# Cross attention with 8 heads: maxima split for both key tiles at once, low value halves summed by TensorE, values and first queries prepared beside the gathers

**Profiler page.** How to read it: one execution, slowest core, us unless ns; L and a number is a source line. 1 busy time by engine, 2 the same in 40 slices (tenths; PEclk the granted TensorE clock), 3 DMA queues, 4 the chain that set the end, 5 groups by cost and what they waited for, 6 DMA issues and landing times.

```text
span 1483.8 us, 19555 instructions
## 1 busy us (share of the span) xinstructions
PE 948.8 (64%) x6532; PEld 638.4 (43%) x6532; DVE 1032.2 (70%) x2123; ACT 491.7 (33%) x881; POOL 685.8 (46%) x753
## 2 busy tenths in 40 slices
PE   1201275876506999920355655669897799796698
PEld 1100144655503666610122322524454598786355
DVE  6998987999503666634699998655556797796432
ACT  2310241000201444400266656322222465564321
POOL 3941614875371333355378878600002353453743
PEclk9655578998557999975555555579998799797799
DMA  9230110110022444354211110300000000000000
GB/s 360 76 99 0 43 43 15 43 43 1 0 103 78 137 149 147 107 187 104 79 30 35 32 31 17 108 0 1 1 1 1 0 1 2 1 1 1 0 29 29
DMA packets 53392, 79.23 MB, mean 53 GB/s; under 512 B 6096, under 2 KB 39760, under 8 KB 52784
## 3 DMA queue, kind: packets, MB, share of 16 engines
q1 hardware_dynamic: 44176, 62.32, 13.2%
q0 software_dynamic: 3504, 10.56, 2.5%
q10 hardware_dynamic: 5616, 5.11, 1.0%
HBM read 56.08 MB, written 24.05 MB: 54 GB/s over the span
## 4 chain that ended last, share of the span: by engine, by line
DVE 38%; PE 37%; POOL 10%; issue 7%; DMA 3%; ACT 3%; SPq 0%; DVEq 0%; POOLq 0%; ACTq 0%
PE bank L1111 7%; DVE work L1354 4%; PE bank L2300 4%; PE bank L1133 3%; PE bank L1690 2%; DVE work L1369 2%; POOL work L676 2%; POOL expert_rows L1027 2%; DVE work L1905 2%; PE bank L1699 2%; PE bank L247 2%; DVE work L418 2%; PE bank L287 2%; DVE work L555 2%; DVE stats L209 2%
## 5 line engine op out<-in xcount | busy, mean ns | idle before, releaser
L1439 ACT ACTIVATE work<-bank 128x512 f32<-128x512 f32 x128 | 71.8, 600 | 160.2 <-PE bank L1479 157.6
L1032 POOL TENSOR_TENSOR wq<-stg,wq 128x512 bf16<-128x512 f32 x39 | 60.2, 1542 | 130.0 <-ACT wq L1079 130.0
L1111 PE MATMUL bank<-work,stg 128*128 x468 | 110.0, 386 | 0.7 <-issue 0.7
L1458 PE MATMUL bank<-work 48*128 48x256 bf16 x256 | 38.9, 403 | 99.5 <-DMA work<-query_halves 69.7
L1354 DVE TENSOR_REDUCE work<-bank 128x2 f32<-128x512 f32 x128 | 82.1, 683 | 22.2 <-PE bank L1458 21.2
L972 DVE COPY stg<-bank 128x512 bf16<-128x512 bf16 x39 | 16.6, 425 | 109.2 <-PE bank L1097 109.2
L234 POOL TENSOR_TENSOR rstd<-veps,nhalf 128x4 f32<-128x4 f32 x32 | 32.9, 1077 | 126.4 <-DVE veps L228 126.4
L1823 POOL TENSOR_TENSOR work<-work,a_c 128x512 f32<-128x512 f32 x64 | 65.9, 1045 | 45.3 <-DVE a_c L1908 45.0
L676 POOL TENSOR_TENSOR work<-ctxT 128x256 f32<-128x256 f32 x128 | 74.9, 613 | 25.3 <-PE bank L767 25.0
L247 PE MATMUL bank<-ident,xn 128*128 128x128 f32 x160 | 35.7, 408 | 67.7 <-DVE xn L237 67.7
L2138 PE MATMUL bank<-work 128*128 128x17 f32 x512 | 69.3, 269 | 12.6 <-ACT work L2035 12.6
(11 more groups left out here) (324 smaller groups left out, 2720.0 us busy)
## 6 DMA issues: line engine op xcount, KB each, us to landing
stg<-in_experts SPq DMA_DIRECT2D x24, 512.0 KB, 3.6
xT<-in_keys SPq DMA_DIRECT2D x16, 512.0 KB, 4.1
expert_rows<-work SPq DMA_DIRECT2D x1, 4992.0 KB, 32.0
xT<-expert_rows SPq DMA_DIRECT2D x39, 128.0 KB, 2.0
expert_outs<-xn ACTq DMA_DIRECT2D x39, 128.0 KB, 1.8
key_halves<-xT SPq DMA_DIRECT2D x16, 256.0 KB, 4.3
work<-key_halves SPq DMA_DIRECT2D x16, 256.0 KB, 5.9
query_halves<-work SPq DMA_DIRECT2D x48, 64.0 KB
```

Source lines behind the costliest of these rows:

```text
L1111: last = nc.tensor.matmul(bank[1 + 2 * (j % 2) + u][:, :], m4_xg[j % 3][:, (a * CK + c) * P:(a * CK + c + 1) * P], w[:, o:o + I1], start=c ...
L1439: nc.scalar.activation(a2_p[n % 4], bank[2 + hh][:, :], ACT.Exp).then_inc(a2_exp, 1)
```

**Starting point.**

| | before |
|---|---|
| median of 3 runs | 1485.12 us |
| the profiled execution, its own time | 1485.55 us |
| its span | 1483.8 us |
| VectorE (DVE) busy | 1032.2 us, 70% of the span |
| TensorE (PE) busy | 948.8 us, 64% |
| GpSimd (POOL) busy | 685.8 us, 46% |
| ScalarE (ACT) busy | 491.7 us, 33% |

**Reference program.**

```python
x = x + jnp.tanh(g_ffn[1]) * _L1_ffn_ref(_layernorm(x, axis=-1), gate_w, w1, w2, w3)
x = x + jnp.tanh(g_xattn[2]) * _L2_xattn_ref(_layernorm(x, axis=-1), ctx_2048, ctx_2048, gamma)

# _L2_xattn_ref: q (16, 128, 256), k and v (16, 128, 256), 8 heads, dq = dv = 16, Lq = Lk = 256
qk = jnp.einsum('bhdq,bhdl->bhql', qh, kh) * scale
sm = jax.nn.softmax(qk, axis=-1)
ret = jnp.einsum('bhql,bhdl->bhdq', sm, vh)
ret = gamma * ret.reshape(B, Dv, Lq)
```

**Change tried.**

- The maxima of a batch are split in one piece: three copies and two subtractions of 128x16 in place of six and four of 128x8; the order of the rows is put right by the DMA that reads them back. The copy of the turned rows (`rows_out`) moves from VectorE to ScalarE.
- The value tile of a head has 16 high columns, a column of ones and 16 low columns. TensorE adds the product with the low columns onto the first 16 columns of the same accumulator: three matmuls in place of two per piece. VectorE divides the result once per batch, straight from PSUM.
- The values of all 16 batches have tiles of their own: ScalarE makes the high halves at the end of the expert stage, VectorE the low halves, between the gathered batches. GpSimd made both in the attention.
- Of the low halves of the exponentials, that of each batch's last head moves from GpSimd to VectorE.
- Statistics and roots go by groups of four batches. The first two queries follow the first group. The last eight gathered batches are added in the steps 0 to 7 of the attention, one in each.
- The lag from scores to shifted scores goes from 6 to 7 steps; the load of the next stage's expert weights (`m2_pool_load`) comes behind the gathers, and that of the last stage's weights behind the attention, as its tile holds values.

```diff
+        def returned(dve, b):
+            dve.wait_ge(m4_back[b % NGAT], 32 * (b // NGAT + 1))
+            g1, g2 = m4_gat[b % NGAT]
+            vt.add(nc.vector.scalar_tensor_tensor(xb(b), g1, r2[2][:, b:b + 1], xb(b), ALU.mult, ALU.add))
+            dve.wait_ge(dve_step, vt.now())
+            nc.vector.scalar_tensor_tensor(xb(b), g2, r2[3][:, b:b + 1], xb(b), ALU.mult, ALU.add).then_inc(m4_fin, 1)
+            dve.wait_ge(m4_fin, b + 1)
+            vt.add(token_stats(b))
+            if b % GB == GB - 1:
...
         def attn2_pool(pool):
-            ln_root(pool, 4)
-            pool.wait_ge(x_done[4], X_DONES[4])
-            m2_pool_load(pool)
...
+            for b in range(GB + 2):
+                bring_back(pool, b)
...
+            root(0)
             for b in range(2):
+                bring_back(pool, GB + 2 + b)
                 low_queries(b)
-            vals(0)
+            for b in range(2 * GB, 3 * GB):
+                bring_back(pool, b)
+            root(1)
+            for b in range(3 * GB, B):
+                bring_back(pool, b)
+            root(2)
+            m2_pool_load(pool)
...
             def terms(b):
                 src = a2_nmax[b % 2]
                 for m in range(3):
-                    for u in range(2):
-                        last = nc.vector.tensor_copy(out[:, m, u], view(src)[:, u])
+                    out = a2_mt[b % 2][:, m * 2 * H2:(m + 1) * 2 * H2]
+                    last = nc.vector.tensor_copy(out, src)
                     if m < 2:
                         step(last)
-                        for u in range(2):
-                            last = nc.vector.tensor_tensor(view(a2_left)[:, u], view(src)[:, u], out[:, m, u],
-                                                           ALU.subtract)
-                        step(last)
+                        step(nc.vector.tensor_tensor(a2_left, src, out, ALU.subtract))
                         src = a2_left
...
+            def low(b):
+                n = b * H2 + H2 - 1
+                dve.wait_ge(a2_hi, n + 1)
+                p = a2_ps[n % 8]
+                nc.vector.tensor_tensor(p[:, 2 * C:4 * C], a2_p[n % 4], p[:, 0:2 * C], ALU.subtract).then_inc(a2_lod, 1)
...
-                nc.vector.tensor_copy(num, o[:, :, :, 0:HD2])
-                step(nc.vector.reciprocal(rs, o[:, :, :, HD2]))
-                vt.add(nc.vector.tensor_tensor(num, num, o[:, :, :, HD2 + 1:A2W], ALU.add))
-                dve.wait_ge(dve_step, vt.now())
+                step(nc.vector.reciprocal(rs, o[:, :, :, HD2]))
                 for c in range(CK):
-                    last = nc.vector.tensor_tensor(on[:, c, at * 4:at * 4 + 4], num[:, c],
-                                                   rs[:, c].unsqueeze(2).to_broadcast([P, 4, HD2]), ALU.mult)
+                    last = nc.vector.tensor_tensor(on[:, c], o[:, c, :, 0:HD2],
+                                                   rs[:, c].unsqueeze(2).to_broadcast([P, H2, HD2]), ALU.mult)
...
+            for b in range(GB):
+                returned(dve, b)
+                low_values(b + 2)
+            for b in range(GB, GB + 2):
+                returned(dve, b)
+                low_values(b + 2)
             for b in range(2):
                 queries(b)
+                returned(dve, GB + 2 + b)
+                low_values(GB + 4 + b)
...
+                if k < 2 * GB:
+                    returned(dve, 2 * GB + k)
+                    if 2 * GB + 2 + k < B:
+                        low_values(2 * GB + 2 + k)
...
                 for c in range(CK):
-                    at = (c * 4 + h % 4) * A2W
+                    at = (c * H2 + h) * A2V
                     for lc in range(CK):
-                        for part in range(2):
-                            w = A2W if part == 0 else HD2 + 1
+                        for part, v0, w in ((0, 0, A2V), (0, A2V, HD2), (1, 0, A2V)):
```

More of the change, by code:

```diff
@@ L85, in now @@
         return self.done if self.trip is None else self.trip * self.per + (self.done + self.k)
-X_DONES = {1: NG * 2 + 1, 2: NG * 2 + 1, 3: NG * 2 + 1, 4: 2, 5: B + 1, 6: NG * 2 + 1, 7: B + 1, 8: NG * 2 + 1}
+X_DONES = {1: NG * 2 + 1, 2: NG * 2 + 1, 3: NG * 2 + 1, 5: B + 1, 6: NG * 2 + 1, 7: B + 1, 8: NG * 2 + 1}
 WC = 5760
@@ L189, in program @@
         XT_AT = {1: 0, 2: 9, 3: 14, 4: 23, 6: 32, 7: 41, 8: 46}
-        x_done = {s: sem(f"x_done{s}") for s in STAGES}
+        x_done = {s: sem(f"x_done{s}") for s in STAGES if s != 4}
         gates_ready = sem("gates_ready")
@@ L202, in program @@
         vt, at_, pt = Tally(dve_step), Tally(act_step), Tally(pool_step)
-        STATS_DONE = {2: NG, 3: NG, 4: NG, 5: NG, 6: NG - 1, 7: NG}
+        STATS_DONE = {2: NG, 3: NG, 5: NG, 6: NG - 1, 7: NG}
         def token_stats(b):
@@ L230, in ln_root, with group_root @@
         def ln_root(pool, n):
-            pool.wait_ge(var_ready, n + 1)
+            pool.wait_ge(var_ready, n + 1 if n < 4 else n + NG)
             for g in range(NG):
-                at = slice(g * GB, (g + 1) * GB)
-                nc.gpsimd.tensor_tensor(rstd[:, at], veps[:, at], nhalf[:, at], ALU.pow).then_inc(rstd_ready, 1)
+                group_root(g)
+        def group_root(g):
+            at = slice(g * GB, (g + 1) * GB)
+            nc.gpsimd.tensor_tensor(rstd[:, at], veps[:, at], nhalf[:, at], ALU.pow).then_inc(rstd_ready, 1)
         def normalise(p, g, b, out):
@@ L952, in m1_vector @@
             n = 3
-            prime(dve, x_done[4])
             ln_stats(dve, n)
@@ L1001, in m1_vector @@
                     a2_keys_low(dve, j // 2 - 2)
[L1002 to L1005, removed]
-                dve.wait_ge(dve_step, vt.now())
[L1007 to L1012, removed]
+        def returned(dve, b):
[7 more added lines that the diff above has]
+            if b % GB == GB - 1:
+                dve.wait_ge(dve_step, vt.now())
+                for t in range(b + 1 - GB, b + 1):
+                    last = nc.vector.bn_aggr(mv[:, t, :], stats[:, t, :])
+                vt.add(last)
+                dve.wait_ge(dve_step, vt.now())
+                at = slice(b + 1 - GB, b + 1)
+                nc.vector.tensor_scalar(veps[:, at], mv[:, at, 1], EPS, None, ALU.add).then_inc(var_ready, 1)
         def m1_pool(pool):
@@ L1034, in m1_pool, with bring_back @@
                 pool.wait_ge(m4_out[n], 16 * ((NB1 - 1 - n) // 2 + 1))
[L1035 to L1041, removed]
+        def bring_back(pool, b):
+            if b >= NGAT:
+                pool.wait_ge(m4_fin, b - NGAT + 1)
+            for k in range(2):
+                nc.gpsimd.indirect_dma_start(m4_gat[b % NGAT][k], None, dram["yslots"],
+                                             bass.IndirectOffsetOnAxis(m4_idx[k][:, b:b + 1], 0)).then_inc(
+                                                 m4_back[b % NGAT], 16)
         def m1_scalar(act):
@@ L1171, in m1_sync @@
                 a2_keys_out(sp, b)
-        A2V = HD2
+        A2V = HD2 + 1
         A2W = 2 * HD2 + 1
-        A2L = 6
+        A2L = 7
         QP = H2 // 2
@@ L1184, in program @@
         a2_p = [c5(2 * C) for _ in range(4)]
-        a2_v = [c5(CK * H2 * A2W, BF16).rearrange("p (k h v) -> p k h v", k=CK, v=A2W) for _ in range(2)]
         a2_on = [c5(C) for _ in range(2)]
         a2_qf = [c5(C) for _ in range(2)]
-        a2_num = c5(P)
+        a2_qhl = [c5(2 * C, BF16) for _ in range(2)]
         a2_mt = [c5(P, BF16) for _ in range(2)]
         a2_mT = [c5(P, BF16) for _ in range(2)]
-        c5l = carver(work[:, 0:2816], 2816)
+        VW = CK * H2 * A2W // 2
+        a2_v = [(wa[:, b * VW:(b + 1) * VW] if b < B - 1 else c5(VW)).bitcast(BF16).rearrange(
+            "p (k h v) -> p k h v", k=CK, v=A2W) for b in range(B)]
+        c5l = c5
         a2_nmax = [c5l(2 * H2) for _ in range(2)]
         a2_left = c5l(2 * H2)
-        a2_rs = c5l(H2)
+        a2_rs = c5l(CK * H2)
         a2_rq = c5l(B)
         a2_gate = c5l(1)
-        a2_qhl = [c5l(2 * C, BF16) for _ in range(2)]
         a2_ps = [(xn[:, n // 2, (n % 2) * 2 * C:(n % 2 + 1) * 2 * C] if n < 4 else
@@ L1215, in program @@
         a2_hi, a2_lo = sem("a2_hi"), sem("a2_lo")
-        a2_vready = sem("a2_vready")
+        a2_lod = sem("a2_lod")
+        a2_vh, a2_vready = sem("a2_vh"), sem("a2_vready")
         a2_pv = sem("a2_pv")
@@ L1263, in a2_queries_in @@
         def a2_queries_in(sp, b):
-            sp.wait_ge(a2_ql, b + 1)
+            sp.wait_ge(a2_ql, b + 2)
             if b >= 2:
@@ L1284, in a2_maxima_in, with a2_low_of @@
                 at = u * 64 + A2T
-                sp.dma_start(a2_qst[b % 4][at:at + 3, :],
-                             dram["qmax"][b % 2].rearrange("(u m a) q -> u m (a q)", u=2, m=3)[u]).then_inc(
+                sp.dma_start(a2_qst[b % 4][at:at + 3, :].rearrange("p (t q) -> p t q", q=C),
+                             dram["qmax"][b % 2].rearrange("(m t u c) q -> u m t (c q)", m=3, t=QP, u=2)[u]).then_inc(
                                  a2_min[b % 2], 16)
```

(150 more changed lines are left out.)

5 lines of the change are left out of this document (removed).

**Predicted.** VectorE was taken to bound the attention; 32 us from 14 later batches plus 9 us from the start, the tail unchanged, made 41 us saved, so 1444 us, range 1424 to 1462.

**Effect.** Faster: a run takes 2.3% less time than it did.

The changed kernel takes 1451.66 us, the median of 4 runs (1448.12 to 1453.97), beside 1486.28 us for the kernel before: a ratio of 0.9766, with a 95% interval of 0.9738 to 0.9794, or 34.6 us less. The profiled execution has a span of 1451.8 us; before it was 1483.8.

The account below looks back on a forecast made before the run.

Parts of the forecast that it names:

- What bounds: In a steady attention batch, VectorE was taken as the bound, busy 13.15 of 13.60 us.
- VectorE's work per batch: In a steady attention batch, VectorE's savings less one added low half were to give 11.0 us.
- The split: Splitting a batch's maxima on VectorE: ten instructions of about 0.39 us become five, saving some 1.5 us.
- The division: Dividing a batch's result on VectorE: four products, two copies and two adds become two wider products, saving some 1.7 us.
- The added low half: One low half more on VectorE per batch, priced like a maximum at 0.68 us.
- I take 11.3 us: Steady batch length with VectorE and TensorE overlapping imperfectly: 11.3 us, saving 2.3 us in each of 14 batches, 32 us.
- The start with the first two batches: From first gather through two batches: first scores 28 us earlier, about 19 us given back, 9 us left.
- The collision of the loads with the small transfers: At the attention's start, weight loads collide with small transfers of queries and maxima, costing some 3 us.
- the eight late batches: Eight gathered batches return as about 2 us of VectorE each inside the first two attention batches, 16 us.
- More value matmuls: TensorE gets half as many value matmuls again: plus 1.3 us a batch, to 9.1 us.
- The tail: The stretch behind the last scores was expected to stay as it is.
- The forecast's way to a slower kernel: VectorE's low half and TensorE's value block block each other through in-order lists: batch 15 us, kernel about 1500; slower 0.05.

**Why the prediction was right in sign and range, and which step missed.**

The forecast was 1444 us (1424 to 1462), 41 us gained; measured were 1451.66 us and 34.6 gained. That the total came so close is in good part luck: the batches were forecast 20 us too good and the start 12 us too bad. The main cause of the measured outcome is that both parts of the change act. The attention starts before the gathers end, and at the first maxima of its third batch the changed kernel is 21.0 us ahead; in the fourteen batches behind, which fell from 13.60 to 12.62 us each as VectorE's busy time in one fell from 13.15 to 10.26, it gains 12.0 more up to the last scores. With the early start alone undone the kernel took 1461.91 us, so about 10 to 13 of the 34.6 us hang on it. That kernel was still 9.6 us ahead at its third batch; which part of the change gives these was not run apart.

- **What bounds: right for the kernel before, in part for the reason.** VectorE bound the batch; with GpSimd's passes cut to an eighth of their columns there, which leaves out part of the computation, a batch took 10.60 us in place of 13.60. But 3.0 of its 13.15 busy us were waits for GpSimd, not work.
- **VectorE's work per batch: 10.26 us measured.** The forecast's 11.0 takes the savings off 13.60 us, the length of the batch; taken off VectorE's 13.15 busy us they make 10.5. That sum was close and its parts were not. The split was priced by count (ten instructions of about 0.39 us to five, 1.5 us saved). Done alone in the kernel before, it saved 0.2 us a batch and nothing clear in the total (0.9988, 0.9968 to 1.0008): 3.36 us for five instructions beside 3.57 for ten. In the changed kernel the split is shorter (from 799.51 to 801.34 us, 1.8 us) because GpSimd is idle when its first four links start. The division saved more than the 1.7 us priced: 3.49 us of VectorE's list (1.38 and 2.11) became 0.77. The added low half was priced at 0.68 us, and an instruction of it lasts 0.68 in the steady batch; the cast of the queries grew from 0.29 to 1.13 us, which the forecast did not have.
- **The step that failed: "I take 11.3 us" for a batch, 0.3 us for engines that do not overlap.** The batch takes 12.62 us, with VectorE idle for 2.36. The division and the transposes behind it now stand in the same step, and TensorE's list has the transposes ahead of the next scores: TensorE waits up to 2.38 us for the division, then VectorE 1.39 us for the scores. With the transposes moved behind those scores, and nothing else changed, a batch took 10.97 us and the kernel 1427.65, a ratio to before of 0.9620 (0.9603 to 0.9637). With GpSimd's passes cut short in its place a batch took 10.93 us and the kernel 1425.39 in one run. So either cost by itself, the place in the list or the waits for GpSimd, is more than the 1.3 us by which the batch missed; the saving of the fourteen batches was 12 us where 32 were forecast.
- **The start with the first two batches, 9 us expected: 21.0 measured.** The first scores came 36.3 us earlier (28 expected), and 15.3 were given back (19 expected). Some 6 of the 8 us by which the first scores beat the forecast are a transfer: the first batch's query halves took 9.86 us to land behind the request for the next stage's weights, and take 3.48 now that the loads come later; with the early start undone, and the loads again ahead of the first queries, they took 10.39. The collision of the loads with the small transfers thus moved to the third batch, and there its price of 3 us was too low: that batch's query halves took 10.45 us, and 1.59 with the loads asked for later, its first maxima then coming 9.0 us earlier. That leaves, by difference, about 6 us for the eight late batches priced at 16. Asked for later, the loads slowed the maxima's way through DRAM in the sixth batch instead, which took 17.1 us in place of 12.6, and that kernel's ratio, 0.9732 (0.9706 to 0.9758), overlaps the changed kernel's 0.9766 (0.9738 to 0.9794).
- **More value matmuls, plus 1.3 us of TensorE per batch expected.** They added 0.6 (43.3 to 52.7 us for the sixteen batches). TensorE's busy time in a batch rose from 7.77 to 8.14 us, not to the 9.1 forecast, and is not what holds the batch.
- **The tail, expected to stay, gave 1.7 us.** The forecast's way to a slower kernel was that VectorE's new low half and TensorE's longer value block hold each other up through the in-order lists. Lists did hold each other up, but through the division and the transposes; idle time rose by 1.91 us, two thirds of the 2.89 us by which VectorE's busy time per batch fell, and not all.

**What to carry to other kernels.**

Busy time of VectorE beside a busy GpSimd is not all work: before an instruction count is multiplied by a mean duration, compare the same instruction where GpSimd is idle (0.17 us here) and where it runs (1.07 us), and count the dependent links that meet a pass. When a producer is made shorter or moved, look at what stands behind its consumer in every in-order list: two transposes one place too early cost 22 us here, two thirds of what the whole change won.

**What the runs showed of the hardware.**

A copy, cast or product of VectorE from SBUF to SBUF that starts beside a running GpSimd pass ends with that pass: 128x16 copies took 0.17 us alone and 1.07 beside it, the 128x256 cast 0.29 and 1.13. Instructions that read PSUM did not lengthen: the maxima took 1.29 us a pair and the division's products 0.49 a pair, with full and with shortened GpSimd passes. It works the other way too: two GpSimd passes take 2.79 us where VectorE makes its low half beside them, and 2.27 elsewhere in the same batch. The Trainium skill, page "SBUF — State Buffer", section "Who interferes with whom", has this as an exclusive lock of a port pair that VectorE and GpSimd share, held for a whole instruction; copies and casts can take it and operations with two SBUF inputs contend for it, and reductions on this chip do not. The trace agrees for copies and casts, with 1.07 us against 0.17; the reductions here read PSUM, so their 1.29 us a pair agrees but does not try a reduction from SBUF.

What was not expected was its weight. Cutting GpSimd's passes short gave 52 us in the kernel before, in one run, more than the whole change, although VectorE's idle time in a batch of that kernel was only 0.45 us and its list looked full of work.
